# A decoder layer: attention sums normalised in channel rows after a transfer, instead of in token rows after transposes

**Profiler page.** How to read it: one execution, slowest core, us unless ns; L and a number is a source line. 1 busy time by engine, 2 the same in 40 slices (tenths; PEclk the granted TensorE clock), 3 DMA queues, 4 the chain that set the end, 5 groups by cost and what they waited for, 6 DMA issues and landing times.

```text
span 264.1 us, 5805 instructions
## 1 busy us (share of the span) xinstructions
PE 245.4 (93%) x2288; PEld 180.7 (68%) x2288; DVE 186.6 (71%) x433; ACT 158.2 (60%) x266; POOL 82.1 (31%) x94
## 2 busy tenths in 40 slices
PE   6899979998999989999999998997989999999992
PEld 6885457666777867877787786774755877666661
DVE  2746897588878988988897799789486584345303
ACT  2553356675678557566856756666666384774650
POOL 7592494933106225110620005001013733013000
PEclk9999979999999999999999999999999999999998
DMA  6867693303302120330212033000000000002204
GB/s 209 190 251 245 213 249 124 123 10 122 122 2 106 54 92 11 119 124 0 105 56 95 13 117 122 2 2 5 2 2 0 2 1 2 1 2 79 79 2 159
DMA packets 16766, 21.25 MB, mean 80 GB/s; under 512 B 3283, under 2 KB 10387, under 8 KB 16739
## 3 DMA queue, kind: packets, MB, share of 16 engines
q1 hardware_dynamic: 16307, 20.88, 24.2%
q10 hardware_dynamic: 432, 0.00, 0.1%
HBM read 5.77 MB, written 2.10 MB: 30 GB/s over the span
## 4 chain that ended last, share of the span: by engine, by line
PE 68%; DVE 15%; ACT 8%; issue 5%; POOL 2%; DVEq 0%; ACTq 0%; POOLq 0%
PE bank L814 20%; PE bank L876 8%; PE mx L851 7%; PE bank L992 5%; PE sc L863 4%; DVE smax L408 4%; PE bank L935 3%; PE bank L820 3%; ACT probs L633 3%; PE bank L899 3%; PE mx L981 2%; PE bank L906 2%; PE sc L981 2%; DVE x1n L380 2%; DVE stats L369 2%
## 5 line engine op out<-in xcount | busy, mean ns | idle before, releaser
L633 ACT ACTIVATE probs<-sc 128x1024 f32<-128x1024 f32 x64 | 65.4, 1023 | 40.6 <-PE sc L863 39.4
L408 DVE TENSOR_REDUCE smax<-mx 128x4 f32<-128x1024 f32 x60 | 73.1, 1218 | 12.3 <-PE mx L851 11.8
L275 POOL TENSOR_TENSOR var_eps<-mv,eps 128x2 f32<-128x2 f32 (+1 forms) x20 | 4.0, 198 | 143.8 <-DVE mv L374 143.7
L876 PE MATMUL bank<-probs,v 128*32 128x256 f32 x512 | 34.3, 385 | 0.1
L851 PE MATMUL mx<-ks,qs 64*128 64x256 f32 x240 | 30.2, 330 | 3.5 <-DVE smax L408 3.2
L851 PEld LDWEIGHTS mx<-ks,qs 64*128 64x128 f32 x240 | 17.9, 184 | 17.9 <-issue 8.5
L863 PE MATMUL sc<-qs,ks 64*128 64x256 f32 x256 | 26.7, 286 | 0.4 <-ACT probs L633 0.2
L863 PEld LDWEIGHTS sc<-qs,ks 64*128 64x128 f32 x256 | 19.7, 186 | 2.3 <-ACT probs L633 1.3
L876 PEld LDWEIGHTS bank<-probs,v 128*32 128x32 f32 x512 | 13.4, 109 | 10.5 <-issue 1.2
L992 PE MATMUL bank<-probs,u_sb 128*64 128x256 f32 x128 | 17.3, 391 | 0.2 <-ACT probs L690 0.2
L277 POOL TENSOR_TENSOR rstd<-var_eps,minus_half 128x2 f32<-128x2 f32 (+1 forms) x20 | 15.4, 770 | 1.6
(11 more groups left out here) (168 smaller groups left out, 611.2 us busy)
## 6 DMA issues: line engine op xcount, KB each, us to landing
qs<-q_h SPq DMA_DIRECT2D x16, 256.0 KB
ks<-k_h SPq DMA_DIRECT2D x16, 256.0 KB, 2.5
qs<-q_l SPq DMA_DIRECT2D x8, 256.0 KB
ks<-k_l SPq DMA_DIRECT2D x8, 256.0 KB, 2.4
out_y<-xres SPq DMA_DIRECT2D x8, 256.0 KB, 2.3
xres<-in_x SPq DMA_DIRECT2D x1, 1280.0 KB, 6.8
cbuf<-in_ctx SPq DMA_DIRECT2D x1, 960.0 KB, 9.3
xres<-in_x SPq DMA_DIRECT2D x3, 256.0 KB, 3.2
```

The lines of the kernel that those rows point to most:

```text
L408: dve.tensor_reduce(smax[:, c, :, :, i].rearrange("p t j -> p j t"), scored[:, :].rearrange("p (j t n) -> p j t n", j=2, t=NT), AX.X, ALU. ...
L633: act.activation(probs[g % 2][:, p % 2 * 2:p % 2 * 2 + 2], sc[:, :].rearrange("p (j t n) -> p j t n", j=2, t=NT), ACT.Exp, scale=SCALE).th ...
L876: last = pe.matmul(chunks(4)[j * W:(j + 1) * W, g % 2], vsb[b % 3][:, t, HG * g + j], probs[g % 2][:, j, t], start=t == 0, stop=t == NT - ...
```

**Starting point.**

| what | before |
|---|---|
| time, median of 3 runs | 266.79 us (265.99 to 266.92) |
| the profiled execution | 265.94 us, its span 264.1 us |
| TensorE busy | 245.4 us (93%) |
| VectorE busy | 186.6 us (71%) |
| ScalarE busy | 158.2 us (60%) |
| GpSimd busy | 82.1 us (31%) |
| share of the last-ending chain | TensorE 68%, VectorE 15%, ScalarE 8% |
| VectorE maxima of the scores, L408 | 60 of 1218 ns, 73.1 us busy |
| VectorE product with the reciprocals, L425 | 16 of 425 ns, two per batch |
| VectorE low part of the transposed attention, L390 | 8 of 692 ns, one per batch |

**Computes.**

```python
def _L0_attn_ref(x, Wq, bq, Wk, bk, Wv, bv, Wo, bo):
    q = (x @ Wq.T + bq).reshape(B, S, H, Dh).transpose(0, 2, 1, 3)   # k, v likewise
    scores = jnp.einsum('bhqd,bhkd->bhqk', q, k) / np.sqrt(Dh)
    attn = jax.nn.softmax(scores, axis=-1)
    ctx = jnp.einsum('bhqk,bhkd->bhqd', attn, v)
    return ctx.transpose(0, 2, 1, 3).reshape(B, S, H * Dh) @ Wo.T + bo
...
x = x + _L0_attn_ref(_layernorm(x), ...)
x = x + _L0_xattn_ref(_layernorm(x), ctx_1024, mask_BxS2_bk1, U_w, D_param)   # relu(x U) . relu(ctx U) D, masked softmax, times ctx
x = x + _L0_ffn_ref(_layernorm(x), U1, V1, b1, U2, V2, b2)                    # gelu(x U1 V1 + b1) U2 V2 + b2
```

**Modification.** The value buffer puts the 16 channels of a head on every second of its 32 rows, and the column of ones (the denominator) on row 1. Two transfers for each half of a batch bring `att_raw` to channel rows (`att_sum`, 128 partitions) and the 16 denominators to 16 partitions (`den`). VectorE takes the reciprocal of `den` (16 x 256), splits it in a high and a low part, and two products with a 0/1 matrix spread it over the channel rows in PSUM; one VectorE product of 128 x 512 normalises. Wo is then four plain fp32 products in place of twelve float32r products, with its rows permuted on the host. The attention rows aren't transposed any more, and their high and low parts go. The transposition and the U projection of the cross-attention (`post_x1T`, `post_up`) move from `post` to `prev`, one step later, so that for one more batch they are done in the tail, whose order is new; the rest of the cross-attention moves to later slots of `prev`; PSUM banks and slots are reassigned (the value projection to bank 5, the reciprocal and Wo products to bank 6, the cross-attention to bank 7).

```diff
+            def place_attention(b, half):
+                wait(sp, att_ok, b)
+                sp.wait_ge(av_out, 2 * b + half + 1)
+                groups = slice(2 * half, 2 * half + 2)
+                sp.dma_start(att_sum[:, half], att_raw[0:P:2, groups]).then_inc(att_in[half], 16)
+                sp.dma_start(den[half * HC:(half + 1) * HC], att_raw[1:P:W, groups]).then_inc(den_in[half], 16)
...
-            def attention_normed(p, banks):
-                for t in range(NT):
-                    rows = bank[banks[t]].rearrange("p (h w) -> p h w", w=W)
-                    dve.wait_ge(att_ps, NT * p + t + 1)
-                    dve.reciprocal(att_rec[:, t], rows[:, :, DH]).then_inc(att_rc, 1)
-                    dve.wait_ge(att_rc, NT * p + t + 1)
-                    dve.tensor_tensor(att[:, t].rearrange("p (h w) -> p h w", w=DH), rows[:, :, 0:DH],
-                                      att_rec[:, t, :, None].to_broadcast([P, H, DH]), ALU.mult).then_inc(att_ok, 1)
+            def reciprocals(p):
+                for half in range(NC):
+                    dve.wait_ge(den_in[half], 16 * (p + 1))
+                dve.reciprocal(rec[:], den[:]).then_inc(rec_ok, 1)
+                dve.wait_ge(rec_ok, p + 1)
...
+                dve.tensor_copy(rec_parts[0:H], rec[:]).then_inc(rec_h, 1)
+                dve.wait_ge(rec_h, p + 1)
+                dve.tensor_tensor(rec_parts[W:W + H], rec[:], rec_parts[0:H].bitcast(F32), ALU.subtract).then_inc(rec_l, 1)
+
+            def attention_normed(p, t):
+                for half in range(NC):
+                    dve.wait_ge(att_in[half], 16 * (p + 1))
+                wait(dve, proj_ps, p)
+                dve.wait_ge(bc_ps, p + 1)
+                dve.tensor_tensor(att[:], att_sum[:], chunks(t), ALU.mult).then_inc(att_ok, 1)
...
-            def attention_turned(p, t):
-                pe.wait_ge(av_out, 2 * p + 2)
+            def spread_reciprocals(p, t):
+                if p == 0:
+                    pe.wait_ge(spread_ok, 1)
+                pe.wait_ge(rec_l, p + 1)
+                for c in range(NC):
+                    last = pe.matmul(chunks(t)[:, c], spread[:, c], rec_parts[:], start=True, stop=True)
+                last.then_inc(bc_ps, 1)
+
+            def post_proj(p, t):
+                pe.wait_ge(att_ok, p + 1)
                 for k in range(NT):
-                    for g in range(NG):
-                        last = pe.transpose(bank[t[k]][:, g * P:(g + 1) * P], att_raw[:, g, k * P:(k + 1) * P], ident[:])
-                    last.then_inc(att_ps, 1)
-
-            def post_attT(p, t):
-                pe.wait_ge(att_ok, NT * (p + 1))
-                to_channels(t, att, NT).then_inc(attT_ps, 1)
-
-            def post_proj(p, t):
-                if p == 0:
-                    pe.wait_ge(w_low["wo"], 1)
-                pe.wait_ge(attT_l, p + 1)
-                project_tokens(t, "wo", attT).then_inc(proj_ps, 1)
+                    for c in range(NC):
+                        last = pe.matmul(chunks(t)[:, k], att[:, c, k * P:(k + 1) * P], wo[:, c], start=c == 0, stop=c == NC - 1)
+                last.then_inc(proj_ps, 1)
...
+                    if p == 3:
                         if post is not None:
-                            low_part(7, attT, attT_h, attT_l, post)
-                    if p == 3:
+                            reciprocals(post)
                         if mid is not None:
                             split_max(mid, 0)
-                        if prev is not None:
-                            post_add(prev, 6)
-                    if p == 4 and post is not None:
-                        first_sum(post, 7)
+                    if p == 4:
+                        if post is not None:
+                            attention_normed(post, 6)
+                        if 1 < s < B - 1:
+                            project_stats(s + 1)
...
                     if p == 4:
                         if project is not None:
                             pe.wait_ge(low_ok["q"], NC * (project + 1))
                             project_rows(5, "wk", xT).then_inc(ps["k"], 1)
+                        if post is not None:
+                            pe.wait_ge(mT_ok[1], late + 1)
+                            wait(pe, x1T_l, post)
+                            spread_reciprocals(post, 6)
+                        if prev is not None:
+                            post_xs(prev, 7)
                         if mid is not None:
...
+                            if post is not None:
+                                pe.wait_ge(att_ok, post + 1)
...
                             max_turned(mid, 0, 6)
```

More of the change, by code:

```diff
@@ L102, in decoder_layer @@
         att_raw = sb("att_raw", [P, NG, S])
-        att_rec = sb("att_rec", [P, NT, H])
-        att = sb("att", [P, NT, D])
-        attT = (sb("attT_h", [P, NC, S], F32R), sb("attT_l", [P, NC, S], F32R))
+        att_sum = sb("att_sum", [P, NC, S])
+        den, rec = sb("den", [H, S]), sb("rec", [H, S])
+        rec_parts = sb("rec_parts", [W + H, S], F32R)
+        spread_f, spread = sb("spread_f", [W + H, NC, P]), sb("spread", [W + H, NC, P], F32R)
+        att = sb("att", [P, NC, S])
         x1 = [sb(f"x1_{i}", [P, NT, D]) for i in range(2)]
@@ L130, in chunks @@
             return bank[t].rearrange("p (c n) -> p c n", c=2)
-        w_in = {n: sem(n + "_loaded") for n in (*weights, "bq", "bk", "bv", "mask", "ctx", "attention", "ffn")}
+        w_in = {n: sem(n + "_loaded") for n in (*weights, "wo", "bq", "bk", "bv", "mask", "ctx", "attention", "ffn")}
         w_high, w_low = {n: sem(n + "_high") for n in weights}, {n: sem(n + "_low") for n in weights}
@@ L146, in decoder_layer @@
         sc_ps, exp_done, av_done, av_out = sem("scores_in_psum"), sem("probs_ready"), sem("av_group_done"), sem("av_copied")
-        att_ps, att_rc, att_ok = sem("att_in_psum"), sem("att_reciprocal"), sem("att_normed")
-        attT_ps, attT_h, attT_l = sem("attT_in_psum"), sem("attT_high"), sem("attT_low")
+        att_in, den_in = ([sem(f"{n}{i}") for i in range(NC)] for n in ("att_placed", "den_placed"))
+        rec_ok, rec_h, rec_l, bc_ps, att_ok = (sem(n) for n in ("reciprocals", "reciprocals_high", "reciprocals_low", "reciprocals_spread", "att_normed"))
+        spread_zero, spread_set, spread_ok = sem("spread_zeroed"), sem("spread_set"), sem("spread_ready")
         bo_added, proj_ps, x1_ok = sem("bo_added"), sem("proj_in_psum"), sem("x1_ready")
@@ L216, in _ @@
             for s in range(STEPS):
-                project, mid, late, _, _ = batches(s)
+                project, mid, late, post, _ = batches(s)
+                if post is not None:
+                    place_attention(post, 1)
                 if late is not None:
@@ L230, in _ @@
                         clear_max(project)
-                    for level in range(2):
-                        stack(project, "q", level)
-                    place_max(mid, 0)
[L234 to L237, removed]
+                    for n in "qk":
+                        for level in range(2):
+                            stack(project, n, level)
+                    if late is not None:
+                        place_attention(late, 0)
+                    place_max(mid, 0)
+                else:
+                    if late is not None:
+                        place_attention(late, 0)
+                    if mid is not None:
+                        place_max(mid, 0)
                 if s == 0:
                     sp.dma_start(xres[:, 2:3], rows(2, 3)).then_inc(x_in[2], 16)
-                    weight("wo")
+                    sp.dma_start(wo[:], io["wo"].rearrange("(c p) n -> p c n", p=P)).then_inc(w_in["wo"], 16)
                     sp.dma_start(mask_u8[:], io["mask"].partition_broadcast(P)).then_inc(w_in["mask"], 16)
@@ L301, in add_b2, with spread_rows @@
                 pool.tensor_tensor(pair, pair, b2[:, None, :].to_broadcast([P, FT, D]), ALU.add).then_inc(b2_added, 1)
+            def spread_rows():
+                pool.memset(rec_parts[:].bitcast(F32), 0.0).then_inc(spread_zero, 1)
+                pool.memset(spread_f[:], 0.0).then_inc(spread_zero, 1)
+                for n, first in enumerate((0, W)):
+                    pool.wait_ge(spread_zero, 2)
+                    wait(pool, spread_set, NC * n)
+                    for c in range(NC):
+                        part = spread_f[:, c].rearrange("p (j d g) -> p j d g", j=HG, g=2)
+                        pool.affine_select(out=part, in_=part, compare_op=ALU.not_equal, fill=1.0, base=-first - HC * c,
+                                           pattern=[[-2, HG], [0, DH], [-1, 2]], channel_multiplier=1).then_inc(spread_set, 1)
+                pool.wait_ge(spread_set, 2 * NC)
+                pool.tensor_copy(spread[:], spread_f[:]).then_inc(spread_ok, 1)
             def value_buffer(i):
@@ L328, in _ @@
                     normalise(s + 1)
+                if s == 4:
+                    weight_low("v1")
```

(262 more changed lines are left out.)

215 lines of the change are left out of this document (97 added, 118 removed).

**After the run.** The edit cost 0.52% of the run time.

The changed kernel takes 267.6 us (median of 20 runs, 265.95 to 270.23) where the kernel before takes 266.0 us (median of 20, 264.78 to 267.03; the three runs in the table above are among them). The ratio is 1.0052, with a 95% interval of 1.0029 to 1.0075: half a per cent slower. Medians in this document take in all runs, while the ratios leave out the slow ones, those more than 1.5% above the fastest of the same kernel. The profiled execution has a span of 265.2 us.

The account below looks back on a forecast made before the run. The prediction took TensorE to bound the steady steps: 9.6 us less of its work would give 257 us, and 3.6 us of new waiting, with little change in the tail, made 261.0 us, between 256.5 and 267.0 us.

Parts of the forecast that it names:

- What the reciprocal takes: VectorE, per batch: 256 elements on 16 lanes take about 2.0 us in place of 0.5 us, some 7 ns per element.
- What comes back as waiting: Slots after the fourth and fifth maxima: 0.6 us of new TensorE waiting on each of six steps, 3.6 us.
- TensorE sets the pace: Steady steps: TensorE busy 19.87 of 20 us, so shorter TensorE work shortens the kernel, as long as VectorE keeps up.
- the wait for the spread factors: TensorE, before the turned maxima: waits for the spread factors' product, within the 0.6 us put on each of six steps.
- strongest counter-case: Long reciprocal delays next maximum and score products, 2 us in each of six steps, 12 us: 269 us; slower 0.15.
- The work taken from TensorE: Transposes removed, about 1.5 us per batch, less 0.28 us for spread products: 1.2 us, 9.6 us over eight batches.
- The tail: After the steps: changes little; one batch's transposition and projection moves in, while its own transposes go.

**Why the prediction was wrong.**

The forecast was 261.0 us, from 256.5 to 267.0 us, and faster with a chance of 0.75; the kernel took 267.6 us against 266.0 us. Its sum was 9.6 us less of TensorE's work, 3.6 us of new waiting, and nothing for the tail. Each of the three terms was mis-sized, and the step that failed first of all is the waiting: the traces show 8.0 us of it in place of 3.6 us. With 6.8 us for TensorE's work and 8.0 us of waiting the same sum gives 268.0 us from 266.8 us, close to the measured time.

**The main cause.** The change replaces two short reciprocals per batch (16 elements on each of 128 lanes, 251 ns) by one of 256 elements on each of 16 lanes, which takes 1728 ns, on VectorE, in a stretch of the step in which VectorE has no idle time and TensorE waits for what comes behind it. With that one instruction turned into a copy of the same shape (0.27 us) and nothing else changed, the kernel took 258.26 us, 9.3 us less than with it and 2.9% less than the kernel before. Without the reciprocal's length the change would be a gain of 7.8 us between the medians, and that length takes all of it back and 1.6 us more. Runs at a granted clock of 0.994 and above alone show the same in other sizes: 264.6 us before (three runs), 258.3 us without the division, 266.1 us with it.

**What the reciprocal takes: right.** From 149 ns for 2 elements and 251 ns for 16 the forecast made about 2.0 us for 256; it is 1.73 us. That VectorE would get more work, and in which slots, was right too (1.04 us more in the steady step, 20.34 for 19.30 us, where 1.2 us was forecast). The Trainium skill, "VectorE: DVE Perf Modes", in "First, the fixed hardware budget", says that the reciprocal is made of iterative-divide operations of the hardware with a repeat count of 8. The trace agrees with that in kind: 1728 ns beside 269 ns for a copy of the same 16 x 256; no run here shows the count.

**What comes back as waiting: the step that failed.** The forecast saw that the new work falls behind the fourth and fifth maxima, and yet put only 0.6 us on each of six steps, 3.6 us in all, and none on the tail; no row that it named shows how much of VectorE's idle time (16.23 of 20 us busy) lies in those slots. The division alone costs 9.3 us between the medians and 7.8 us against the runs at a like clock; in the two traces 8.0 us of it can be placed: 0.84 to 0.89 us in each of five steps, 1.5 us in the sixth (19.94 against 18.48 us), 5.7 us in these six, and 2.2 us in the tail (77.35 against 75.12 us). VectorE's idle time lies elsewhere in the step, in front of maxima that it waits for; in the slots of the reciprocal there is none. The kernel before shows it too: with the reciprocal and its split added on a constant, 2.42 us per batch that nobody waits for, it took 285.29 us. Between the two traces that is 18.6 us more for 19.4 us added, of which some 14 us is waiting and the rest TensorE's lower clock after two long waits and a difference ahead of the first added work. "TensorE sets the pace", as the forecast put it, was half of the truth: TensorE was 99% busy, and yet VectorE had little to spare in that slot.

**How it costs: nearly right.** The forecast named the wait for the spread factors (the reciprocals spread over the channel rows), and as its strongest counter-case late maxima and score products, 2 us in each of six steps, with 269 us. That its 269 us lies near the measured time is in part luck: both of its terms were too high (9.6 us and 12 us, for 6.8 us and 8.0 us), and TensorE's waits in front of score products for a maximum grew only from 3.2 to 3.8 us. The waits that are new stand at the spread products (3.5 us) and, behind the normalised attention, at the turned maxima (4.1 us). When the spread products were given the factors of the batch before, so that TensorE didn't wait for the reciprocal at all, the time stayed at 267.21 us: the wait moved behind the normalised attention. What costs is VectorE's time, not the delay up to the factors.

**The work taken from TensorE: too high.** The forecast took off 1.2 us per batch, and priced the plain fp32 products from two products on 120 rows (0.82 us). By the starts of the steady step's products in the trace, the twelve transposes were 1.50 us and the twelve split Wo products 1.68 us; the four plain fp32 products take 1.93 us, not 1.64 us, and the two that spread the reciprocals 0.40 us, not 0.28 us. That leaves 0.85 us per batch, 6.8 us over eight, instead of 9.6 us.

**The tail: wrong as it was put.** It was to change little. In TensorE's work it did: from the last batch's scores on TensorE is busy for 69.17 us before and after. Yet the tail got 0.8 us longer, since TensorE waits there for two long reciprocals, 1.3 and 1.0 us; without the division it is 1.5 us shorter than before.

**What to carry to other kernels.**

The room that an engine has is read slot by slot, not from its share of a step: follow the instructions between which it has no gap, and ask who waits for the last of them. The reciprocal's time on VectorE went by the elements per lane (149 ns for 2, 251 ns for 16, 1728 ns for 256, on 128, 128 and 16 lanes): putting 16 x 256 values on 16 lanes, instead of twice 16 values on each of 128, made a cheap operation long, one that costs several times a copy. Before a change that trades TensorE's work for another engine's, adding the new work on a constant to the old kernel shows in one run whether there is room for it. It is no price: here it gave 18.6 us for the reciprocal with its split, where the division alone costs the changed kernel 8 to 9 us. The old kernel still has the work that the change removes; how much of the difference that makes wasn't measured.

**What had not been expected.**

VectorE's work came through to the time for the most part in a kernel whose TensorE was 99% busy in the steady steps: 19.4 us added in eight places cost 17.5 us in the two traces from the first exponential on, some 14 us of it as waiting. The waiting brought a loss of its own: after two pauses of 2.35 and 2.73 us TensorE ran at 1.2 GHz for some 3.4 us each. And the reciprocal costs 6.3 ns per element ((1728 - 136) / 254, from 256 and 2 elements per lane in the kernel after), where a copy of the whole 256 takes 0.27 us. Four plain fp32 products of 128 x 128 by 256 columns, in two instructions each in the trace, took 1.93 us in a row, 15% more than the twelve split float32r products that they replace (1.68 us): the plain form saved no TensorE time, only the split of the attention on ScalarE (8 of 599 ns) and VectorE (8 of 692 ns).
